# Adding b0 to x by an accumulating DMA from GpSimd instead of a VectorE addition, in a two-layer graph kernel

**Profiler page.** One profiled execution on the slowest core, in us unless ns is written; L12 is line 12 of the kernel. 1 busy time (PEld: TensorE's weight loads), 2 busy tenths in 40 slices (PEclk: granted clock), 3 DMA queues, 4 the chain that ended last, 5 costly groups with the idle time before them and its releaser, 6 DMA issues.

```text
span 1532.2 us, 19920 instructions
## 1 busy us (share of the span) xinstructions
PE 1452.4 (95%) x6951; PEld 671.9 (44%) x6951; DVE 1254.0 (82%) x1697; ACT 946.8 (62%) x1470; POOL 189.2 (12%) x388
## 2 busy tenths in 40 slices
PE   4778999999999999999999999999999999999997
PEld 3433344444444344444444444444444444444443
DVE  8866888798888878888888888889888888887777
ACT  5545556776657666666656756676664766656654
POOL 1312004040202000330023000403021100000000
PEclk9889999999999999999999999999999999999998
DMA  4010323422220333433222233342223043233322
GB/s 182 1 28 16 89 55 63 94 59 49 49 56 29 79 92 57 107 60 69 32 49 66 52 87 62 66 114 52 45 49 83 16 81 56 52 87 69 63 52 79
DMA packets 316626, 97.42 MB, mean 64 GB/s; under 512 B 310256, under 2 KB 311152, under 8 KB 316528
## 3 DMA queue, kind: packets, MB, share of 16 engines
q1 hardware_dynamic: 314800, 95.49, 29.3%
q10 hardware_dynamic: 1728, 0.66, 0.2%
HBM read 13.24 MB, written 8.39 MB: 14 GB/s over the span
## 4 chain that ended last, share of the span: by engine, by line
PE 77%; DVE 14%; issue 4%; ACT 3%; POOL 1%; DMA 0%; DVEq 0%; POOLq 0%; ACTq 0%
PE ps_a L579 27%; PE ps_c L579 13%; PE ps_b L579 6%; PE ps_u L638 6%; PE ps_u L642 6%; PE ps_u L640 6%; PE ps_v L642 4%; PE ps_v L640 4%; PE ps_v L638 4%; DVE t_lo L1133 1%; ACT ysc L830 1%; DVE ny_lo L1212 1%; DVE rh L1243 1%; DVE stats L1190 1%; DVE nx_lo L1212 1%
## 5 line engine op out<-in xcount | busy, mean ns | idle before, releaser
L579 PE MATMUL ps_a<-t_hi,nx_hi 128*128 128x512 f16 x592 | 226.1, 382 | 12.5 <-DVE m_lo L1248 9.0
L579 PE MATMUL ps_a<-t_lo,nx_hi 128*128 128x512 f16 x592 | 226.2, 382 | 0.0
L579 PE MATMUL ps_a<-t_hi,nx_lo 128*128 128x512 f16 x592 | 226.0, 382 | 0.0
L885 ACT ACTIVATE rh<-ps_v,bias,w_inv 128x512 f32<-128x512 f32 x160 | 124.1, 776 | 88.9 <-PE ps_v L642 88.9
L881 ACT ACTIVATE m_hi<-rh 128x512 f16<-128x512 f32 x144 | 90.2, 628 | 129.7 <-DVE rh L1243 129.2
L872 ACT ACTIVATE rh<-ps_a 128x512 f32<-128x512 f32 x144 | 84.9, 589 | 134.8 <-PE ps_a L579 115.7
L1293 DVE TENSOR_TENSOR rh<-rh,area 128x512 f32<-128x512 f32 x160 | 109.3, 691 | 65.3 <-ACT rh L890 62.1
L325 POOL TENSOR_TENSOR mean<-stats 128x16 f32<-128x16 f32 x16 | 15.8, 986 | 971.8 <-DVE stats L1171 561.9
L1248 DVE SCALAR_TENSOR_TENSOR m_lo<-rh,m_hi 128x512 f16<-128x512 f32 x144 | 98.7, 690 | 43.5 <-ACT m_hi L881 38.2
L890 ACT ACTIVATE rh<-ps_u,bias,w_inv 128x512 f32<-128x512 f32 x160 | 120.0, 773 | 22.3 <-PE ps_u L642 20.9
L898 ACT ACTIVATE area<-ps_u,bias,w_inv 128x512 f32<-128x512 f32 x160 | 122.2, 770 | 18.8 <-PE ps_u L642 18.8
(11 more groups left out here) (181 smaller groups left out, 3111.0 us busy)
## 6 DMA issues: line engine op xcount, KB each, us to landing
xr<-in_x_dram SPq DMA_DIRECT2D x6, 1024.0 KB, 5.2
out_dram<-xr SPq DMA_DIRECT2D x6, 1024.0 KB, 4.1
area<-in_adj_dram SPq DMA_DIRECT2D x8, 512.0 KB, 8.6
nx_hi<-s SPq DMA_TRANSPOSE x128, 2.4
nx_lo<-s SPq DMA_TRANSPOSE x128, 2.5
area<-in_x_dram SPq DMA_DIRECT2D x2, 1024.0 KB, 5.2
nx_hi<-h_hi SPq DMA_TRANSPOSE x96, 2.4
nx_lo<-h_lo SPq DMA_TRANSPOSE x96, 2.5
```

Of the source, the lines that this page charges most:

```text
L579: last = nc.tensor.matmul(o[:, :], a[:, PLACE[k], j, :], b[:, k, j, :], start=(opens and j == 0 and n == 0), stop=(j == HB - 1 and n == 2) ...
L885: nc.scalar.activation(cand[:, q, :], V_BANK[q][:, :], ACT.Tanh, bias=bias[:, BV:BV + 1], scale=w_inv[:, CAND:CAND + 1]).then_inc(cand_rea ...
```

**Timings so far.**

| what | value |
|---|---|
| time, median of 3 runs (lowest, highest) | 1534.25 us (1533.73 to 1534.74) |
| the profiled execution: time, span | 1534.01 us, 1532.2 us |
| TensorE (PE) busy | 1452.4 us, 95% |
| VectorE (DVE) busy | 1254.0 us, 82% |
| ScalarE (ACT) busy | 946.8 us, 62% |
| GpSimd (POOL) busy | 189.2 us, 12% |
| the chain that ended last | PE 77%, DVE 14%, issue 4%, ACT 3%, POOL 1% |

**Computes.**

```python
h = relu(layernorm(x))
x = x + adj @ (h @ w0) + b0            # layer 0; b0 has 128 values, one for each feature
h = relu(layernorm(x))                 # layer 1: a gated graph network of 5 steps on h
for _ in range(5):
    m = adj @ h
    z = sigmoid(m @ wz + h @ uz + bz);  r = sigmoid(m @ wr + h @ ur + br)
    v = tanh(m @ wv + (r * h) @ uv + bv)
    h = (1 - z) * h + z * v
x = x + h
```

**Change tried.** The eight additions of b0 (four groups, two slots) leave VectorE's program. GpSimd issues a DMA for each instead, which reads `b0_rows` (128 features in each partition) sixteen times over and adds it to the tile of x in SBUF. It waits for the same semaphores as the addition did. In GpSimd's program the transfer of slot 0 of the first group stands between the moments of layer 0 and the scaling of the weights, that of slot 1 behind the scaling; in the other groups both stand between the moments of layer 0 and those of layer 1. `x_biased` becomes one semaphore for each slot, which counts 16 for each transfer.

```diff
-        x_biased = sem("x_biased")
+        x_biased = [sem(f"x_biased{k}") for k in range(2)]
...
+            def bias_x(p, slot):
+
+                n = n_layer(p, slot)
+                pool.wait_ge(b0_in, 16)
+                pool.wait_ge(y_ready[0], 4 * n + 4)
+                pool.dma_start(xr[n % 4], b0_rows[:, :].unsqueeze(1).to_broadcast([P, 2 * BLOCKS, D]),
+                               accum_op=ALU.add).then_inc(x_biased[slot], 16)
+
             for slot in range(2):
                 moments(pool, 0, 0, slot)
+            bias_x(0, 0)
             scale_weights()
+            bias_x(0, 1)
             for slot in range(2):
                 moments(pool, 0, 1, slot)
             for p in range(1, GROUPS):
-                for layer in range(2):
-                    for slot in range(2):
-                        moments(pool, p, layer, slot)
+                for slot in range(2):
+                    moments(pool, p, 0, slot)
+                for slot in range(2):
+                    bias_x(p, slot)
+                for slot in range(2):
+                    moments(pool, p, 1, slot)
...
-            def bias_x(p, slot):
-                n = n_layer(p, slot)
-                dve.wait_ge(b0_in, 16)
-                dve.wait_ge(y_ready[0], 4 * n + 4)
-                nc.vector.tensor_add(xr[n % 4], xr[n % 4], b0_rows[:, :].unsqueeze(1).to_broadcast([P, 2 * BLOCKS, D])
-                                     ).then_inc(x_biased, 1)
-
             def layer_sum(p, slot):
 
                 n = n_layer(p, slot)
                 x1 = xr[n % 4]
-                dve.wait_ge(x_biased, n + 1)
+                dve.wait_ge(x_biased[slot], 16 * (p + 1))
...
-                    bias_x(0, 0)
                     layer_sum(0, 0)
...
-                    if slot == 1:
-                        bias_x(p, 1)
                     sum_m(g, 0, LAYER_ORDER)
...
-                        bias_x(0, 1)
...
-                        bias_x(p + 1, 0)
```

**After the run.** New time over old: 0.998, so close to no change.

| | kernel before | with the change |
|---|---|---|
| time, median (lowest to highest), 18 runs each | 1534.36 us (1532.95 to 1536.29) | 1531.43 us (1530.48 to 1533.23) |
| ratio, 95% interval | | 0.998 (0.9973 to 0.9988) |
| the profiled execution: span | 1532.2 us | 1528.7 us |
| TensorE (PE) busy | 1452.4 us | 1452.2 us |
| VectorE (DVE) busy | 1254.0 us | 1236.8 us |

The change is 2.9 us faster, 0.19%, and the interval excludes no change. VectorE loses 17.2 us of work; the end comes 2.9 us earlier.

A forecast was written before the change was run, and what follows sets the result against it. The prediction took TensorE to bound the kernel almost everywhere, with GpSimd's issue on the path at the opening. It summed 1534.25 - 2.3 - 0.5 + 5 + 1 to about 1537.5 us, range 1531 to 1547 us.

The forecast's parts named there:

- an even chance of slower: Whole kernel: slower 0.50, within 0.2% 0.33, faster by over 0.2% 0.17.
- the price of GpSimd's issue: First group, slot 0's DMA between GpSimd's moments and weight scaling: 2 to 8 us, likely 5, falling on the path in full.
- the 5 us: Likely time GpSimd spends building slot 0's transfer at the opening, added in full to the forecast time.
- the 1 us: Allowance added for the transfers sharing DMA engines with transposes of later steps, for none of which TensorE waits.
- The addition of slot 0: Opening, ahead of the layer's sums, moments and next norm: without this addition the chain is 2.3 us shorter.
- The addition of slot 1: Opening: no gain priced; its DMA comes behind the scaling and should be through before layer 1's moments.
- The six later additions: Later groups, where TensorE bounds: 13.7 us of VectorE work go, at most 0.5 us comes back in the end.
- The transfers' load: Later steps: transfers share the engines with transposes; TensorE waits for none of these, 1 us allowed.
- The way to end on the other side: GpSimd hands over in about 1 us: start 1.3 us shorter, later VectorE waits 2 us less, 1531 us; faster 0.17.

**Why the prediction was wrong.**

The prediction was 1537.5 us with a range of 1531 to 1547 us, and an even chance of slower. The time, 1531.43 us, is inside the range near its low end, and on the other side: faster by 2.9 us.

**The main cause.** In the first group TensorE runs out of work while layer 1's norm of a slot is made: VectorE's sums and statistics, GpSimd's moments, ScalarE's norm. (In the later groups no wait of TensorE before the program's end is over 1.66 us, and none changed by more than 0.02 us.) VectorE's addition of b0, 2.28 us, stood at the head of this chain once for each slot. Taken off, ScalarE's 3.3 us of waiting for the moments before the two norms vanish, and the two waits of TensorE behind them shrink from 9.00 to 7.03 us and from 3.52 to 1.96 us, together 3.5 us, as much as the profiled spans differ. With only these two additions moved to DMA the kernel took 1531.56 us beside 1533.79 us; with only the six others moved it took 1533.90 us beside the same 1533.79 us.

**The step that failed: the price of GpSimd's issue, and that it lies on the path.** The prediction read TensorE's idle 5.79 us up to 64.87 us as a wait for the weights that GpSimd scales, whose scaling ended 2.5 us before it, and put 5 us of issue time on the path. Both halves were wrong. The issue takes GpSimd 2.05 to 2.27 us, the low end of the 2 to 8 us allowed. And the wait is for the bank that ScalarE empties behind slot 1's norm (57.92 + 6.26 us, then 0.57 us for the evacuation to 64.65 us); its releaser was given only as "issue", and nearness in time was taken for cause. No run was made to move that norm, but in two of the traces a lower clock of TensorE before it made it 0.9 us late (evacuation from 65.00 and 65.02 us, for 64.08 us), and TensorE's wait ended 0.9 us later with it, at 65.80 and 65.82 us. That it is not the weights was run: with GpSimd held for 7.39 us ahead of the scaling the kernel took 1534.47 us beside 1533.78 us (this is one of the two traces; the other, with b0 left out, held nothing); with 26.01 us the wait ended at 64.72 us, while the kernel took 1548.12 us, and a new wait of 15.55 us appeared at the weights' transposes, at 72.29 us in the kernel before. There was room of 9.9 us, and 2.7 us of it are used now. Without the 5 us the prediction's own sum gives 1532.5 us, faster than before: this term alone turned the sign. Without the 1 us too it gives 1531.45 us, the measured time, and that is luck: slot 1's addition had no term in it.

**The addition of slot 0: near in size at its place, by luck.** The prediction gave 2.3 us back there, the length of the addition; TensorE's first wait ends 2.30 us earlier (105.30 to 103.00 us) and is 1.97 us shorter. GpSimd's last moment came 3.48 us earlier (94.78 to 91.30 us), but the norm started only 2.28 us earlier (95.04 to 92.76 us), since ScalarE then first had to finish roundings of slot 1's product: the chain is shorter than the work beside it, and the gain is cut there. In the two traces in which TensorE ran at the lower clock from 79 to 82 us the first wait is 7.03 us whether the additions are on VectorE or left out, so this gain is not in every execution. Alone it is worth little: with only slot 0's addition moved the kernel took 1533.34 us beside 1533.78 us (ratio 0.9996, 0.9987 to 1.0005), and TensorE's second wait grew by 0.75 us.

**The addition of slot 1: missed.** It was the second of the first group, and the prediction counted six of eight as worth little and priced one. It stood at 112.43 us directly ahead of slot 1's sums; its chain made ScalarE wait 1.45 us and TensorE 3.52 us. With both additions of the first group gone TensorE's wait is 1.56 us shorter.

**The six later additions: right.** At most 0.5 us was forecast for 13.7 us of VectorE's work. TensorE is as busy in those stretches as before (14.00 of 14.00 us), and the kernel with these six moved is at a ratio of 1.0001 (0.9993 to 1.001).

**The transfers' load: 1 us was allowed, none was found.** The load itself is there: beside a transfer transposes of the steps' sums take 5.2 to 8.9 us to land, for 2.4 to 2.7 us before, but no wait of TensorE is longer by it. The transfers take 13.6 us to land, not near the 5.2 us of the loads, but the time from issue to use was longer still: the first goes out at 58.25 us and is read at 78.54 us. Leaving b0 out altogether gave 1531.95 us in a comparison of its own, a ratio of 0.9985, against 0.998 for the change.

**The way to end on the other side** was named: an issue of about 1 us, and 1531 us. The time fits, its reasons only in part. The issue took twice that and was off the path, and the further gain was not that of the later waits on VectorE, which did not shrink. That the two numbers meet is luck.

**What to carry to other kernels.**

Work taken off an engine is worth what the wait behind it is worth at that place: here 17 us off VectorE gave 2.9 us, all of it from the two pieces ahead of a norm that TensorE waited for. An idle time marked "issue" has no releaser; before a price is put on it, look in the program for what the next instruction waits for, and find the instruction that really uses the work suspected (here the transposes, 7 us later). Work beside the path can be held on purpose to measure its room: once within it, once beyond it. And one wait in two traces is not a proof: where TensorE came to it late at a lower clock, it was as short with the additions in place as without them.

**What the runs showed of the hardware that was not expected.**

- An accumulating DMA of 1 MB, issued by GpSimd, from SBUF into SBUF in pieces of 512 bytes, holds GpSimd for 2.05 to 2.27 us and lands after 13.6 us (median of the six into `xr`), for 5.2 us of a plain load of x of the same size. The Trainium skill, "DMA: Bandwidth & Descriptors", section "Anatomy of one DMA — SWDGE (gpsimd) path", gives a fit of 2.0 us plus the bytes at 436 GB/s; for 1 MB that is an estimate of 4.4 us, and this accumulating transfer took three times as long. Here the measurement decides.
- Beside such a transfer, which loads the DMA engines to 0.91 of their time for 14 us, the transposing DMAs of the steps' sums took about three times as long: they landed after 7.0 and 8.0 us (medians of two each, 1114 to 1128 us), for 2.4 and 2.7 us in the kernel before. In the 14 us of each of the six later transfers such medians are 5.2 to 8.9 us, for 2.4 to 2.7 us before. No wait of TensorE grew by it. The page's median over all 128, 2.4 us both times, hides it.
- Behind the first of the two waits TensorE works at the lower level of its clock, 1.2 GHz. In the kernel before, the granted clock is 0.50 from 105 to 108 us and 0.70 from 108 to 112 us; with the change 0.50 from 103 to 106 us and 0.96 from 106 to 110 us. What this gives is lost again later: from 168 to 174 us it is 0.50 with the change and 1.00 before. Later single stretches differ too: 0.83 from 530 to 540 us and from 1250 to 1260 us before, from 890 to 900 us with the change. So the lead of the changed kernel is not steady, 2.04 us at 436 us, 3.72 us at 798 us and 2.02 us at 1157 us, with no wait between them changed by over 0.02 us. The mean over the span is 0.986 in both and TensorE's busy time differs by 0.2 us, so the gain between these two executions is not the clock's.
